# A second pass over edges in batches of five pairs, with the sigmoid from its own table and the product on VectorE

## What was changed

The first pass stores `total` in the layout that the second pass loads, in two stores for each group; a pair is then loaded with one transfer of 1 MB into a ring of ten places. ScalarE works in place on batches of five pairs, with instructions over two and over three pairs, and loads the table of the function it needs. VectorE makes the product, one-hot tiles 32 nodes wide for each half group, and four adds for each pair. On the path taken here the pass is unrolled. `X` and `H` leave SBUF after the first stage and are loaded again in the node update. Cut to its core:

```diff
 # first pass, ScalarE: the store
-                        a.dma_start(total_d[:, ds(g * GROUP, GROUP)], tot[:, u, :]).then_inc(tot_out[u], 16)
+                        rows = total_d[ds(i * P, P), :].rearrange("(h f) c -> f h c", h=2)
+                        for part in range(2):
+                            a.dma_start(rows[:, :, part * GROUP + u * HALF:part * GROUP + (u + 1) * HALF],
+                                        tot[part * F:(part + 1) * F, u, :].rearrange("f (h e) -> f h e", h=2)).then_inc(tot_out[u], 16)
...
+        RING, BATCH = 10, 5
-        Ft, Ct = sb("Ft", W2, fp32, pairs_of_totals), sb("Ct", W2, fp32, pairs_of_totals)
+        ring = sb("ring", [P, RING, 2, 2, HALF], fp32, pairs_of_totals)
+        def load_totals(sp, r, k, nu):
+            from_ = total_d[ds(k * P, P), :].rearrange("p (t u e) -> p t u e", t=2, u=2)
+            sp.dma_start(ring[:, r, :, 0:nu, :], from_[:, :, 0:nu, :]).then_inc(total_in[r], 16)
...
 # second pass, VectorE
+                    def multiply(k, r, n, last):
+                        v.wait_ge(sig_r, k + 1)
+                        v.wait_ge(soft_r, k + 1)
+                        nc.vector.tensor_tensor(ring[:, r, 0, 0:nu, :], ring[:, r, 0, 0:nu, :], ring[:, r, 1, 0:nu, :],
+                                                ALU.mult).then_inc(msg_t_r, 1)
+                    def hots(k, r, n, last):
+                        nc.vector.tensor_tensor(hot2[:, r % 2, 0:nu, :, :].rearrange("p u s w -> p (u s) w"),
+                                                iota_w[:, 0:WINH].unsqueeze(1).to_broadcast([P, nu * SLOTS, WINH]),
+                                                rel_all[:, ds(2 * k, nu), :, :].rearrange("p u h s -> p (u h s)").unsqueeze(2).to_broadcast([P, nu * SLOTS, WINH]),
+                                                ALU.is_equal).then_inc(hots_r, 1)
+                    def adds(k, r, n, last):
+                        for u in range(1 if last else 2):
+                            firsts = [v.value_load(base_i[0:1, ds(4 * k + 2 * u + h, 1)], min_val=0, max_val=N - 1) for h in range(2)]
+                            for h, first in enumerate(firsts):
+                                q = 4 * k + 2 * u + h
+                                if h == 0:
+                                    v.wait_ge(summed, 2 * k + u + 1)
+                                if late(q, 1):
+                                    v.wait_ge(added, q)
+                                window = agg[0:F + 1, ds(first, WINH)]
+                                nc.vector.tensor_tensor(window, window, ps_s[2 * (r % 2) + u][:, h, :], ALU.add).then_inc(added, 1)
+                        parts = [(by_edge, 1), (all_windows, 1)] if general else [(hots, 1), (by_edge, 1), (adds, 2)]
+                        batches(v, ([(softplus_wide, 0)] if wide else []) + [(multiply, 0)] + parts, not general and not wide)
...
 # second pass, ScalarE
+                    def sigmoids(members):
+                        a.preload_act_table_set("sigmoid_and_others")
+                        for k, count in members:
+                            arrived(k, count)
+                            at = place(0, k, count)
+                            nc.scalar.activation(at, at, ACT.Sigmoid, bias=filt[:, 1:2], scale=filt[:, 0:1]).then_inc(sig_r, count)
+                    def softplus(members):
+                        for k, count in members:
+                            arrived(k, count)
+                            at = place(1, k, count)
+                            nc.scalar.activation(at, at, ACT.Exp, bias=core[:, 1:2], scale=core[:, 0:1]).then_inc(exp_c, count)
+                        for k, count in members:
+                            at = place(1, k, count)
+                            a.wait_ge(exp_c, k + count)
+                            nc.scalar.activation(at, at, ACT.Ln, bias=1.0).then_inc(soft_r, count)
+                        for k in range(0, PAIRS, 2 * BATCH):
+                            first, second = batch(k, 0), batch(k + BATCH, 1)
+                            sigmoids(first)
+                            a.preload_act_table_set("natural_log_exp_and_others")
+                            softplus(first)
+                            softplus(second)
+                            sigmoids(second)
...
 # second pass, GpSimd
-                        nc.gpsimd.tensor_tensor(msg_t[at], sig[at], soft[at], ALU.mult).then_inc(msg_t_r, 1)
 # second pass, TensorE
+                            for s in range(SLOTS):
+                                done = nc.tensor.matmul(ps_s[2 * b + u][:, s // 4, :], msg[:, 2 * b + u, s, :], hot2[:, b, u, s, :],
+                                                        start=(s % 4 == 0), stop=(s % 4 == 3))
...
 # node update, SyncE
+                    sp.dma_start(H2[:, :, :], h_tab.rearrange("(p t) f -> p t f", t=NT)).then_inc(nodes_in, 16)
+                    sp.dma_start(X2[:, :, :], x.rearrange("(p t) f -> p t f", t=NT)).then_inc(nodes_in, 16)
```

More of the change, by code:

```diff
@@ L170, in build_gnn @@
         with ExitStack() as st:
+            X, H = sb("X", [NP, NT, F], fp32, st), sb("H", [NP, NT, F], fp32, st)
             d_rows = sb("d_rows", [NG, GROUP], i32, st)
@@ L565, in _ @@
                     when_fits(a, stage)
-                    a.wait_ge(tot_out[0], 16 * (PAIRS + 2))
-                    a.wait_ge(tot_out[1], 16 * (PAIRS + 1))
+                    a.wait_ge(tot_out[0], 32 * (PAIRS + 2))
+                    a.wait_ge(tot_out[1], 32 * (PAIRS + 1))
                 @block.tensor
@@ L626, in build_gnn @@
         filt, core = sb("filt", [P, 3]), sb("core", [P, 3])
-        W2 = [P, 2, 2, HALF]
+        RING, BATCH = 10, 5
+        assert PAIRS % RING == 0 and RING == 2 * BATCH
         pairs_of_totals = ExitStack()
-        Ft, Ct = sb("Ft", W2, fp32, pairs_of_totals), sb("Ct", W2, fp32, pairs_of_totals)
[L631 to L637, removed]
+        ring = sb("ring", [P, RING, 2, 2, HALF], fp32, pairs_of_totals)
+        total_in = [sem(f"total_in{r}") for r in range(RING)]
+        def load_totals(sp, r, k, nu):
+            from_ = total_d[ds(k * P, P), :].rearrange("p (t u e) -> p t u e", t=2, u=2)
+            sp.dma_start(ring[:, r, :, 0:nu, :], from_[:, :, 0:nu, :]).then_inc(total_in[r], 16)
         with ExitStack() as st:
@@ L657, in _ @@
                     sp.dma_start(gb[:, 1:2], bn1_b.rearrange("(f a) -> f a", a=1)).then_inc(gb_in, 16)
-                    for k in range(2):
+                    for k in range(RING):
                         load_totals(sp, k, k, 2)
@@ L716, in _ @@
                     pe.wait_ge(picked, 1)
-                    pe.wait_ge(bn, 8)
+                    pe.wait_ge(bn, 7)
                     for k in range(2):
@@ L724, in build_gnn, with __init__ @@
         class WindowSums:
-            def __init__(self, name, st, into, rows, places):
-                self.into, self.rows = into, rows
+            def __init__(self, name, st, into, rows, ps):
+                self.into, self.rows, self.ps = into, rows, ps
                 self.d_e = sb(name + "_d_e", [P, 2, SLOTS], i32, st)
[L733 to L736, removed]
+                self.rel = sb(name + "_rel", [P, SLOTS], fp32, st)
+                self.hot = sb(name + "_hot", [P, SLOTS, WIN], fp32, st)
                 self.d_in = [sem(f"{name}_d_in{u}") for u in range(2)]
@@ L756, in load_dst, with one_hot @@
                 load_by_edge(sp, lambda p, h, q: by_half(self.d_e, u)[p, h, q], dst, g, tail, self.d_in[u])
-            def one_hot(self, v, u, place, base, count):
-                nc.vector.tensor_scalar(self.rel[:, place, :], self.d_e[:, u, :], base, None, ALU.subtract).then_inc(self.rel_ready, 1)
+            def one_hot(self, v, u, base, count):
+                nc.vector.tensor_scalar(self.rel[:, :], self.d_e[:, u, :], base, None, ALU.subtract).then_inc(self.rel_ready, 1)
                 v.wait_ge(self.rel_ready, count + 1)
-                return nc.vector.tensor_tensor(self.hot[:, place, :, :],
+                return nc.vector.tensor_tensor(self.hot[:, :, :],
                                                iota_w[:, :].unsqueeze(1).to_broadcast([P, SLOTS, WIN]),
-                                               self.rel[:, place, :].unsqueeze(2).to_broadcast([P, SLOTS, WIN]),
+                                               self.rel[:, :].unsqueeze(2).to_broadcast([P, SLOTS, WIN]),
                                                ALU.is_equal)
@@ L771, in dst_arrived @@
                 v.wait_ge(self.d_in[u], 16 * i + 16 * (TAIL_LOADS if tail else 1))
[L773 to L795, removed]
             def all_windows(self, v, i, u, g, tail):
@@ L807, in all_windows @@
                 v.sem_inc(self.d_used, 1)
-            def products(self, pe, general, lhs, g, b, u):
-                def tiles(place, hots):
-                    for s in range(SLOTS):
[L813 to L826, removed]
@@ L832, in build_gnn, with products @@
-        with ExitStack() as st:
```

(177 more changed lines are left out.)

120 lines of the change are left out of this document (15 added, 105 removed).

## The computation

```python
h = jnp.maximum(_layernorm(x, axis=-1), 0.0)
total = jnp.concatenate([h[src], h[dst], edge_attr_64], axis=1)      # 103125 x 192
total = batch_norm(total @ W_full + b_full, bn1_g, bn1_b)            # over all edges
filter_fea, core_fea = jnp.split(total, 2, axis=1)                   # 64 and 64
nbr_msg = jax.nn.sigmoid(filter_fea) * jax.nn.softplus(core_fea)
atom_update = jax.ops.segment_sum(nbr_msg, dst, num_segments=3125)
x = x + jax.nn.softplus(h + batch_norm(atom_update, bn2_g, bn2_b))
# then: a second graph convolution on layernorm(x), added to x
```

## The kernel as it stood

| | before |
|---|---|
| time, median of three (range), us | 1623.51 (1621.12 to 1625.63) |
| profiled execution: span, us | 1622.5 |
| TensorE busy, us (share of the span) | 1326.1 (82%) |
| VectorE busy, us | 1137.5 (70%) |
| ScalarE busy, us | 760.4 (47%) |
| GpSimd busy, us | 946.9 (58%) |

### Its profile

How to read it: one execution, slowest core, us unless ns; L and a number is a source line. 1 busy time by engine, 2 the same in 40 slices (tenths; PEclk the granted TensorE clock), 3 DMA queues, 4 the chain that set the end, 5 groups by cost and what they waited for, 6 DMA issues and landing times. The chain is left out here.

```text
span 1622.5 us, 29405 instructions
## 1 busy us (share of the span) xinstructions
PE 1326.1 (82%) x5915; PEld 660.6 (41%) x5915; DVE 1137.5 (70%) x3261; ACT 760.4 (47%) x1071; POOL 946.9 (58%) x877
## 2 busy tenths in 40 slices
PE   1499989999999999999999989997367676740899
PEld 1333333333333333333333333332156565630566
DVE  7157767777776676777667766775488999867783
ACT  0134333344343343443344334443499999923462
POOL 5377777777777777777777777775044444420000
PEclk9999989999998999999999989998588989865798
DMA  1344545555554554555455544453388888701000
GB/s 53 84 127 129 133 115 133 128 131 133 132 132 112 132 133 128 132 133 132 115 129 133 133 126 125 124 132 97 93 208 208 211 210 209 182 3 40 3 8 11
DMA packets 253117, 195.94 MB, mean 121 GB/s; under 512 B 186342, under 2 KB 194189, under 8 KB 253091
## 3 DMA queue, kind: packets, MB, share of 16 engines
q1 hardware_dynamic: 212691, 116.15, 31.6%
q10 hardware_dynamic: 14544, 52.96, 8.3%
q0 software_dynamic: 25856, 26.53, 7.8%
HBM read 138.54 MB, written 56.99 MB: 121 GB/s over the span
## 5 line engine op out<-in xcount | busy, mean ns | idle before, releaser
L437 POOL DMA_INDIRECT Z<-h_tab,idx x808 | 800.1, 990 | 273.8 <-issue 259.8
L580 PE MATMUL ps_tot<-hot_t,B_win 64*128 64x512 f32 x404 | 388.2, 1092 | 0.0
L471 DVE TENSOR_SCALAR hot_key<-iota_key,key 128x800 bf16<-128x800 int16 x808 | 361.3, 447 | 0.0
L617 PE MATMUL ps_cnt<-hot_key,hot_lo 128*128 128x416 bf16 (+1 forms) x1616 | 332.5, 366 | 0.0
L617 PEld LDWEIGHTS ps_cnt<-hot_key,hot_lo 128*128 128x128 bf16 x1616 | 163.3, 106 | 301.8 <-issue 203.6
L543 ACT ACTIVATE ZT<-ps_z 128x512 f32<-128x512 f32 x202 | 110.2, 594 | 369.1 <-PE ps_z L587 369.1
L592 PE MATMUL ps_tot<-ZT,w_edge 128*128 128x512 f32 x404 | 208.7, 641 | 39.2 <-ACT ZT L543 37.2
L550 ACT ACTIVATE count<-ps_cnt 128x416 f32 (+1 forms) x404 | 183.7, 509 | 102.3 <-DVE ps_cnt L483 90.0
L470 DVE TENSOR_SCALAR hot_lo<-iota_lo,lo_f 128x128 bf16<-128x128 int16 x808 | 224.0, 277 | 2.0
L558 ACT ACTIVATE tot<-ps_tot 128x512 f32<-128x512 f32 x202 | 120.7, 598 | 214.5 <-PE ps_tot L580 214.5
L498 DVE BATCH_NORM_STATS2 stats<-tot 128x512 f32 (+1 forms) x200 | 137.7, 689 | 111.8 <-ACT tot L558 110.8
(11 more groups left out here) (167 smaller groups left out, 1049.8 us busy)
## 6 DMA issues: line engine op xcount, KB each, us to landing
total_d<-tot ACTq DMA_DIRECT2D x101, 512.0 KB
Z<-in_edge_attr SPq DMA_DIRECT2D x201, 128.0 KB
d_row<-in_dst SPq DMA_DIRECT2D x100, 256.0 KB, 4.1
Ft<-total_d SPq DMA_DIRECT2D x100, 256.0 KB, 3.9
Ct<-total_d SPq DMA_DIRECT2D x100, 256.0 KB, 4.6
Z<-h_tab,idx POOLq DMA_INDIRECT x808
B_win<-b_tab SPq DMA_DIRECT2D x101, 32.0 KB
idx<-in_src SPq DMA_DIRECT2D x100, 4.0 KB
```

The source lines that it names most:

```text
L437: pool.indirect_dma_start(Z[:, u, s, 0:F], None, h_tab[:, :], bass.IndirectOffsetOnAxis(ap=idx[:, u, s:s + 1], axis=0)).then_inc(gathered[ ...
L471: done = nc.vector.tensor_scalar(hot_key[:, h, s, :], iota_key[:, :], key[:, u, 1, 4 * h + s:4 * h + s + 1], None, ALU.is_equal)
L580: return nc.tensor.matmul(ps_tot[h][:, :], B_win[:, place, :], edges, start=False, stop=stop)
L617: last = nc.tensor.matmul(ps_cnt[h][k][:, :, :], hot_lo[:, h, s, :], hot_key[:, h, s, a0 * WINH:b0 * WINH], start=(s == 0), stop=(s == 3))
```

## Forecast, written ahead of the run

VectorE was to replace ScalarE as the bound: 232 us for the second pass, plus 14 us before and 3 us at the end, 249 us instead of 264. With stores, 1623.5 - 15 + 1, about 1609 us, range 1585 to 1640.

## Timing with the edit

The kernel now needs 1.3% more time.

The kernel became slower: 1646.18 us, the median of four runs (1641.69 to 1651.43), against 1623.21 us before in the same set. The ratio is 1.0134, with a 95% interval from 1.0104 to 1.0163. The profiled execution has a span of 1639.9 us, 17.4 us above the 1622.5 us of before.

The account below looks back on a forecast made before the run.

Parts of the forecast that it names:

- ScalarE stops being the bound: Second pass: ScalarE falls from 5.0 us for a pair to 3.2 to 3.4 with table loads, and VectorE takes its place.
- 14 us before the first product: Start of the second pass: 14 us while ScalarE finishes the sigmoids, exps and a logarithm of the first batch.
- 4.6 us for a pair on VectorE: Second pass: product 1.15 us, one-hot 0.65, two PSUM copies 1.25, four adds 1.55; 232 us for the pass.
- the four adds: VectorE, second pass: a chain of four, each 0.22 us with 0.20 us idle before it, about 1.55 us for a pair.
- The other terms: VectorE, for each pair: product 1.15 us, one-hot about 0.65, the two copies out of PSUM about 1.25.
- strongest way to the other side: Adds with starts read into registers cost 0.7 us apiece, VectorE 5.7 us a pair, kernel 1664 us; slower overall: chance 0.21.
- TensorE stays below VectorE: Second pass: TensorE had 3.4 us of work a pair and gets half the columns in the sums, so it stays below.
- The two stores for each group: First pass: storing in two transfers for each group was put at 1 us more.

## Afterwards

### Why the prediction was wrong

The forecast was 1609 us, with faster as the likeliest outcome; measured were 1646.18 us, slower by 1.34%, outside the range of 1585 to 1640 us.

**Main cause of the measured outcome.** ScalarE, full before at 5.0 us for a pair, was relieved, but two new limits of nearly the same height stood in its place, and the second pass took 281.0 us against 270.9 before. On VectorE, the register reads of the window starts (where in `agg` each add goes) leave 1.26 us idle before the third add of every pair, which makes 5.12 us for a pair where 4.6 were forecast. On TensorE, the sums and transposes without a gap at 1.2 GHz make 5.23 us. Either holds the pass near 5.1 to 5.2 us when the other is gone. With eight further matmuls for each pair, whose result nobody reads, the clock stayed at 0.98, and a pair still took 5.13 us and the pass 280 us. With the reads moved ahead of the first add instead, and the parameters of the node update loaded first, a pair took 5.23 us at a clock of 0.51 and the pass 277 us. With the reads moved and the further matmuls in, the pair fell to 4.06 us, the pass from 281 to 230 us, and the kernel to 0.9816 of the time before. The product on VectorE and the batches of five did free the time; it was lost at these two places. Beside the pass, the node update lost another 10.2 us to a wait for its parameters.

**ScalarE stops being the bound: right.** It went from 200.00 us busy in 200 to 127.19 us.

**14 us before the first product: right.** From ScalarE's first table load to the first product 14.4 us passed.

**4.6 us for a pair on VectorE: wrong, in the four adds.** The forecast gave the adds 1.55 us, 0.22 us for each and 0.20 us idle, as in the kernel before. They took 2.19 us, because the two reads for the second group, 0.52 us each on the sequencer, lie between the adds and behind no other work. In the kernel before the two reads of a pair ran beside the copies and a one-hot of 2.7 us (1,301.3 to 1,302.8 us in one pair, with the add at 1,304.6 us), and no row showed them as idle time. The other terms held: product, one-hot and copies took 2.93 us from start to start, against 3.05. The extra 0.52 us for a pair makes 26 us over the pass. The forecast named these reads as its strongest way to the other side, at 0.7 us for an add and 5.7 us for a pair (its own terms, 3.05 and four times 0.7, add up to 5.85); measured were 0.55 and 5.12 us. That case had half of the mechanism, at too high a price, and nothing of the clock.

The Trainium skill, "Perfetto Trace Analysis", sections "Sequencer-only Instruction" and "DVE / Act Engine Instruction", says that an operation is pushed into a queue and the sequencer goes on, while work of the sequencer itself holds it. The trace agrees: with the reads ahead of all adds they ran while product, one-hot and copies worked, and the idle time fell from 1.26 to 0.20 us.

**TensorE stays below VectorE: wrong, by its clock.** The forecast took 3.4 us for a pair from a stretch at a clock of 0.94 and expected less with half the columns. Half the columns saved next to nothing, as two rows at a clock of 1.00 show, the first of the kernel before, the second of the changed one:

```profile
1189.74 2.08 PE L813 MATMUL b_ps<-b_hot,msg 128*65 128x64 f32 x32
```

```profile
1186.87 2.03 PE L1003 MATMUL ps_s<-hot,msg 128*65 128x32 f32 x32
```

With 1.07 us for the 8 transposes that is 3.1 us for a pair, so at that clock the term held. But at about 1,195 us the granted clock fell, and it was at 0.50 to the end of the pass, where the same work needs 5.23 us. This alone would have cost the whole gain: with the reads moved alone, the kernel still took 1.0066 of the time before. Just ahead of the fall TensorE had waited 1.83 us for a product, but that alone doesn't explain it: with the reads moved the clock fell behind waits of 0.76 to 1.13 us, and the kernel before waited up to 1.7 us in nearly every pair and held a mean of 0.94. No run gave the changed kernel its sums of 64 columns back, so what part the halved columns have isn't shown either. Why the clock fell stays open.

The Trainium skill, "TensorE: Matmul & The Clock Gate", Part 1, says that the lower clock is the default and that activity releases it. The rows agree in part: with eight more matmuls in each pair the clock stayed up. But here TensorE stood without a gap in the records for some 240 us, and the clock did not rise. With only the order of the node update's loads changed, it did rise once in the same second pass, after some 75 us without a gap, and fell back within 8 us.

**The node update was not in the sum.** The diff loads `H` and `X` again, 781 KB each, ahead of the five small loads on the same queue. The forecast gave this no term; it cost 10.2 us. With the small loads first, this stage took 6.9 us less, and 3.3 us more than before, since the large loads then arrive late for their own use.

**The two stores for each group: 1 us forecast, not resolved.** The first pass ended 1.8 us earlier in the profiled execution, but its end varied by 13 us between executions of the same first pass.

The books: the forecast change was -14 us. The pass gave +10 instead of -15, the node update +10 instead of 0, the first pass -2 instead of +1, the rest -1. That is the +17 us between the two profiled executions. The medians are 23 us apart: the profiled execution of the changed kernel was the fastest of its four runs, which lie 10 us apart, and where the others lost more is not shown.

### What to carry to other kernels

When a bound is lifted, cost the next engine with its sequencer's work too: a register read that is hidden behind a long operation turns into idle time once operations are short, and it belongs ahead of the work that can cover it. An engine's cost taken at one granted clock holds only as long as that clock does; where it isn't known what keeps the clock up, the lower level needs a price of its own in the sum. When two limits have nearly the same height, removing either one shows little, so an experiment that undoes one alone must not acquit it: remove both. And put a queue's small, urgent loads ahead of the large ones.

### What the runs showed of the hardware

- A value read from SBUF into a register on VectorE costs about 0.52 us of its sequencer: 0.30 for the load, 0.19 for register operations and 0.02 for the assertion on its limits.
- TensorE can be busy without a gap in the records and stay at 1.2 GHz: with 32-column sums the granted clock was 0.50 from 1,196 us to the end of the pass. In two other executions with the same matmuls it rose in the middle of the pass, for about 7 us in one and, with a dip of 3 us, for 38 us in the other. Eight further matmuls for each pair, 1.04 us of work, held it at 0.98 to 1.00. What exactly decides it was not settled.
- At a clock of 1.00, 32 sums took 2.03 us with 32 columns each and 2.08 us with 64.
- Two adds of 65 x 32 in a chain took 0.50 us together, at 0.18 us each, so some 0.14 us lay between them, against 0.20 us between two adds of 65 x 64.
- The loads of a pair in one transfer, in longer pieces, moved 426 GB/s at a DMA share of 1.01 (1,160 to 1,164 us); the four transfers of the kernel before, in packets of about 2 KB, moved 252 GB/s at 1.04 in its own first loads (1,156 to 1,160 us).
